# Finished results stored by another engine after the last load, and part of the last convolution's products taken earlier

**Trace summary.** How to read it: one execution, slowest core, us unless ns; L and a number is a source line. 1 busy time by engine, 2 the same in 40 slices (tenths; PEclk the granted TensorE clock), 3 DMA queues, 4 the chain that set the end, 5 groups by cost and what they waited for, 6 DMA issues and landing times.

```text
span 446.6 us, 7990 instructions; the slowest of 8 cores (440.9 to 446.6 us)
## 1 busy us (share of the span) xinstructions
PE 399.4 (89%) x3258; PEld 272.9 (61%) x3258; DVE 228.1 (51%) x501; ACT 147.6 (33%) x416; POOL 45.0 (10%) x84
## 2 busy tenths in 40 slices
PE   1985896999898959989989999949799999999987
PEld 1872673776666837857757668537654744754435
DVE  2589946909539148176264381974365064062221
ACT  1266833315132142142221321423264063061122
POOL 7018000000000000000000000700302020004000
PEclk9997998999998997998888888867788888888888
DMA  8999999999999999999999999999999999999910
GB/s 187 311 332 335 317 323 327 335 322 305 328 332 338 312 328 330 339 318 329 312 336 327 328 321 330 326 333 339 322 332 332 332 332 327 328 330 324 311 71 22
DMA packets 35781, 138.07 MB, mean 309 GB/s; under 512 B 4048, under 2 KB 4736, under 8 KB 35232
## 3 DMA queue, kind: packets, MB, share of 16 engines
q1 hardware_dynamic: 35408, 136.85, 94.0%
q0 software_dynamic: 272, 0.69, 0.4%
q10 hardware_dynamic: 64, 0.02, 0.1%
HBM read 136.49 MB, written 1.05 MB: 308 GB/s over the span
## 4 chain that ended last, share of the span: by engine, by line
PE 47%; DMA 32%; DVE 16%; ACT 2%; issue 2%; SPq 0%; DVEq 0%; ACTq 0%
DMA ring<-in_w_k 25%; PE pb L679 13%; PE pb L889 8%; PE pb L906 8%; DMA out_ring<-in_wout_w 5%; PE pb L739 4%; DVE acc L1398 3%; PE pb L933 3%; DMA x_sb<-in_x 2%; PE pb L730 2%; PE pb L963 2%; PE pb L939 2%; PE pb L664 2%; DVE xc L1311 1%; DVE xc L1294 1%
## 5 line engine op out<-in xcount | busy, mean ns | idle before, releaser
L739 PE MATMUL pb<-ring,xs 128*32 128x256 f32 x1024 | 70.7, 412 | 0.0
L1398 DVE SCALAR_TENSOR_TENSOR acc<-vT,consts,acc 128x528 f32<-128x528 f32 (+1 forms) x64 | 56.5, 883 | 1.7
L906 PE MATMUL pb<-out_ring,wfT 128*32 128x320 f32 x512 | 52.3, 507 | 0.4 <-DMA out_ring<-in_wout_w 0.4
L679 PE MATMUL pb<-fl_hi,w_hi 128*128 128x512 f32 (+1 forms) x176 | 45.4, 404 | 3.6 <-DVE o_sb L1417 1.2
L1386 DVE TENSOR_REDUCE st<-pb 80x4 f32<-80x512 f32 x8 | 5.5, 687 | 78.4 <-PE pb L710 78.4
L739 PEld LDWEIGHTS pb<-ring,xs 128*32 128x32 f32 x1024 | 30.1, 115 | 24.6 <-issue 6.9
L679 PE MATMUL pb<-fl_hi,ring_lo 128*128 128x512 f32 (+1 forms) x192 | 44.3, 375 | 0.0
L679 PEld LDWEIGHTS pb<-fl_hi,w_hi 128*128 128x128 f32 x176 | 32.7, 208 | 17.7 <-issue 8.9
L679 PE MATMUL pb<-fl_lo,w_hi 128*128 128x512 f32 (+1 forms) x176 | 41.1, 378 | 2.0 <-DVE fl_lo L1371 2.0
L679 PEld LDWEIGHTS pb<-fl_hi,ring_lo 128*128 128x128 f32 x192 | 35.4, 198 | 5.3
L1348 DVE TENSOR_TENSOR ring_lo<-ring,w_hi 128x1024 fp32r<-128x1024 f32 x22 | 26.7, 1222 | 22.6 <-ACT w_hi L1047 22.6
(11 more groups left out here) (211 smaller groups left out, 583.3 us busy)
## 6 DMA issues: line engine op xcount, KB each, us to landing
ring<-in_wv_w SPq DMA_DIRECT2D x128, 512.0 KB, 18.9
out_ring<-in_wout_w SPq DMA_DIRECT2D x63, 640.0 KB, 17.4
ring<-in_wqk_w SPq DMA_DIRECT2D x16, 512.0 KB, 18.7
ring<-in_w_k SPq DMA_DIRECT2D x8, 512.0 KB, 18.5
ring<-in_w_q SPq DMA_DIRECT2D x8, 512.0 KB, 18.4
ring<-in_w_v SPq DMA_DIRECT2D x8, 512.0 KB, 17.8
out_p<-in_wout_p SPq DMA_DIRECT2D x4, 1024.0 KB, 13.7
x_sb<-in_x SPq DMA_DIRECT2D x4, 512.0 KB, 8.8
```

What stands on the lines that cost most here:

```text
L679: ins = mm(o, w[:, f * D:f * D + D], t[:, f, :].rearrange("p (g t) -> p g t", t=GT)[:, :, tok], start=k == 0 and f == 0, stop=k == 2 and f ...
L739: ins = mm(banks[B_WV][WT * j:WT * j + WT, 0:256], xs[:, q % (2 * PER_HEAD), :], w[:, 256 * j:256 * j + 256], start=q == 0, stop=q == WVW - 1)
L906: ins = mm(banks[B_OW[i % 2]][WT * j:WT * j + WT, 0:OCOLS], wfT[:, (h % 2) * 4 + h // 2, :], w[:, OCOLS * j:OCOLS * j + OCOLS], start=h == ...
L1398: done(v.scalar_tensor_tensor(out=fo, in0=fi, scalar=consts[:, DWP + t:DWP + t + 1], in1=fo, op0=ALU.mult, op1=ALU.add))
```

**Old kernel.**

| | before |
|---|---|
| median of 3 runs | 445.9 us (444.28 to 446.73) |
| the profiled execution's own time | 448.3 us |
| its span on the slowest core, 7 | 446.6 us |
| span, mean clock: core 0, 2 | 440.9 us, 0.941; 443.4 us, 0.946 |
| span, mean clock: core 5, 7 | 445.5 us, 0.825; 446.6 us, 0.868 |
| TensorE (PE) busy, core 7 | 399.4 us, 89% |
| VectorE (DVE), ScalarE (ACT), GpSimd (POOL) busy | 51%, 33%, 10% |
| HBM read, written | 136.49 MB, 1.05 MB; 308 GB/s over the span |
| granted clock 418 to 430 us, core 5, core 7 | 1.00, 0.81 |
| last load lands, core 7, core 5 | 430.1 us (its first half), 432.0 us |
| last VectorE addition of core 7 begins | 443.38 us |

**Task.**

```python
# x: (32, 16, 64, 64)
...
wf = _merge(wf) @ Wout_w                 # 1024 -> 32*32*16 for each of the 4 windows
wfeat = wfeat + wf                       # wfeat: the patch branch, scaled
out = wfeat.reshape(b, WN, WN, WS, WS, C).transpose(0, 5, 1, 3, 2, 4).reshape(b, C, SZ, SZ)
y = out + x
...
def _L1_conv_ref(x, w1, b1, w2, b2):
    out = _conv2d_same(x, w1, b1)        # 3x3, 16 -> 16 channels, zero padding
    out = jax.nn.relu(out)
    out = _conv2d_same(out, w2, b2)
    return out + x
```

**Modification.** SyncE stores everything: once it has seen the last load land, it issues the pieces of the groups 1 to 7 one after the other, each after its own addition; GpSimd stores nothing. In group 7 TensorE takes part of the first convolution after head 5, before the last two heads: a product with a 32-row block of halo_z as weights and 384 columns opens the bank, then come the products that read only columns which are already complete (the column on the left of the group and those on the far side), five of them with 128 or 64 columns. Behind the last head the three products of the own rows have 256 columns instead of 384, and the two of the halo rows 320 and 256 instead of 384.

```diff
--- before.py
+++ after.py
@@ -379,7 +379,7 @@
         s_hzv = sem("halo_z_ready")
         s_c2 = sem("conv2_ready")
         s_fin = sem("result_ready")
-        s_st = [sem(f"result_stored{k}") for k in range(2)]
+        s_st = sem("result_stored")
         s_last_half = sem("first_columns_of_last_load")
 
         block = ctx.enter_context(nc.Block())
@@ -537,9 +537,11 @@
                 if n in OUT_P_AT:
                     out_p_load(OUT_P_AT.index(n))
                 out_ring_load(n)
-            for i in range(GROUPS - 2, GROUPS):
-                store(sp, s_st[0], i)
-            sp.wait_ge(s_st[0], 16 * (finished(GROUPS - 1) - finished(GROUPS - 3)))
+
+            sp.wait_ge(s_out_slot[(WOW - 1) % len(out_ring)], 16 * ((WOW - 1) // len(out_ring) + 1))
+            for i in range(1, GROUPS):
+                store(sp, s_st, i)
+            sp.wait_ge(s_st, 16 * finished(GROUPS - 1))
 
 
         @block.gpsimd
@@ -640,9 +642,6 @@
                     below = halo_y[32:64, cols, :].rearrange("p w (m y b) -> p w m y b", m=2, y=2)[:, :, :, 1, :]
                     done(gp.tensor_tensor(out=below, in0=below, in1=x_out[32:64, cols_in, :].rearrange("p w (m b) -> p w m b", m=2), op=ALU.add))
                 pool.sem_inc(s_res, 1)
-            for i in range(1, GROUPS - 2):
-                store(pool, s_st[1], i)
-            pool.wait_ge(s_st[1], 16 * finished(GROUPS - 3))
 
 
         @block.tensor
@@ -939,6 +938,46 @@
                     ins = mm(conv1_bank(i), toep[:, 0, k, :], flat(columns(halo_y, *whole(conv1_part(i)), shift)), start=False, stop=k == 4)
                 ins.then_inc(s_c1, 1)
 
+            def last_conv1_ready():
+
+
+                last = GROUPS - 1
+                col, stride, n, _ = conv1_part(last)
+                bank = banks[B_C1][:, 0:2 * n * RB].rearrange("p (h n k) -> p h n k", h=2, n=n)
+                pe.wait_ge(s_z, last)
+
+                def take(t, k, at, step, shift, start):
+                    v = t[:, 1 + col + shift + at:1 + col + shift + at + 1, :]
+                    src = bass.AP(v.tensor, v.offset, [v.ap[0], [stride * RB, 2], [step * RB, 2], [1, RB]])
+                    return mm(bank[:, :, at:at + step + 1:step, :], toep[:, 0, k, :], src, start=start, stop=False)
+
+                mm(conv1_bank(last), halo_z[96:P, 0:4, :].rearrange("p w r -> p (w r)"), flat(columns(halo_z, col, stride, 2, n, 0, slice(96, P))),
+                   start=True, stop=False)
+                take(y_sb, 0, 0, 1, -1, False)
+                take(y_sb, 2, n - 2, 1, 1, False)
+                take(y_sb, 1, 0, n - 1, 0, False)
+                mm(bank[:, :, 0, :], toep[:, 0, 3, :], flat(columns(halo_y, col, stride, 2, 1, -1)), start=False, stop=False)
+                take(halo_y, 4, n - 2, 1, 1, False)
+
+            def last_conv1_own_rows():
+
+                last = GROUPS - 1
+                col, stride, n, _ = conv1_part(last)
+                bank = conv1_bank(last)
+                pe.wait_ge(s_ya, last + 1)
+                for k in range(3):
+                    at = 2 - k
+                    mm(bank[:, :, at * RB:(at + GC) * RB], toep[:, 0, k, :], flat(columns(y_sb, col + at, stride, 2, GC, k - 1)), start=False, stop=False)
+
+            def last_conv1_halo_rows():
+
+                last = GROUPS - 1
+                col, stride, n, _ = conv1_part(last)
+                bank = conv1_bank(last)
+                pe.wait_ge(s_hyv, last + 1)
+                mm(bank[:, :, RB:n * RB], toep[:, 0, 3, :], flat(columns(halo_y, col + 1, stride, 2, n - 1, -1)), start=False, stop=False)
+                mm(bank[:, :, 0:GC * RB], toep[:, 0, 4, :], flat(columns(halo_y, col, stride, 2, GC, 1)), start=False, stop=True).then_inc(s_c1, 1)
+
             def conv1_beside(i):
 
                 at = whole(conv1_part(i))
@@ -1008,9 +1047,11 @@
                         conv2_own_rows(i - 1)
                     if h + sooner == 5 and i > 1:
                         conv2_halo_rows(i - 1)
+                    if h + sooner == 6 and sooner:
+                        last_conv1_ready()
             window_out_transpose(GROUPS - 1)
-            conv1_own_rows(GROUPS - 1)
-            conv1_halo_rows(GROUPS - 1)
+            last_conv1_own_rows()
+            last_conv1_halo_rows()
             conv1_beside(GROUPS - 1)
             last_conv2()
 
```

**Estimate beforehand.** Bound by the weight stream into out_ring on full-clock cores, by TensorE on a throttled one. Core 7's +0.6 us and core 5's -2.5 us bracketed the change, no change likeliest, on the faster side: 445.0 us, between 442.8 and 447.0.

**After the run.** Change in run time: -0.85%.

| | before | after |
|---|---|---|
| median, 13 runs each | 445.57 us | 442.15 us |
| ratio of the times | | 0.9915, 95% interval 0.9893 to 0.9937 |
| profiled execution: own time, span | 448.3, 446.6 us | 443.42, 441.6 us |
| spans of the cores | 440.9 to 446.6 us | 436.0 to 441.6 us |
| mean granted clock of the cores | 0.819 to 0.946 | 0.884 to 0.949 |

The change is faster by 0.85% (0.63 to 1.07%), or 3.8 us of the 445.9 us shown ahead. The profiled execution of before had one die at 0.82 to 0.87.

What follows compares the result with a forecast made beforehand.

Steps and rivals of the forecast that it cites:

- The stores' bytes delay the last loads by about 2 us: Core 5: GpSimd's six stores lay among the last loads, 0.4% of the span, 1.8 us; loads land about 2 us sooner.
- The early products cost 2.5 us at the full clock, mostly in a wait, and give 1.0 us back: Core 5, group 7: remaining 2 us of waiting covers most of 2.5 us of early products; 1.0 us back behind the heads.
- A core whose clock is held at 0.81 is bound by TensorE and gains nothing, +0.6 us: Core 7: last two heads end 1.7 us later, 1.1 us back behind them, sum +0.6 us; earlier loads can't help.
- 2.9 us forecast: Core 7, clock 0.81: six early products, 12 passes; clearing one 2 x 0.44 us, other five 2.0 us, together 2.9 us.
- The time falls between the held and the unheld core, with no change the likeliest: Whole kernel: slowest core decides, gain falls between cores 7 and 5; same 0.53, faster 0.36, slower 0.11.
- -2.5 us: Core 5, stream's end and behind: heads 1.5 us earlier, 1.0 us back behind them, sum -2.5 us.
- strongest counter-case: Whole kernel: unthrottled, stream-bound cores set the time in most executions, giving 443.2 us, over 0.5% faster; no separate chance given.
- The stores on SyncE end in time: Kernel's end: stores moved to SyncE end long before the last one is due; end behind the last addition stays.

**Why the prediction was wrong in size though right in direction.**

The main cause of the outcome: GpSimd stored 0.69 MB of finished results in the last 30 us of a weight stream that kept the DMA engines full (core 0: issued from 399.5 us on, the stream's end at 427.5 us), and these bytes put off the last loads, which nearly every core waits for (1.1 us or more from 385 us on, in 58 of the 64 core traces of the eight profiles). With only the stores moved behind the last load the kernel took 0.9929 of the time before (0.9905 to 0.9954); with GpSimd still storing, but only once the last load had landed, 0.9943 (0.9923 to 0.9963); with SyncE storing 0.56 MB ahead of the last loads 0.9990 (0.9970 to 1.0009). It is the place of the stores that counts, and not the engine or the queue that issues them. The last load landed 20.1 to 20.7 us after its issue in place of 22.7 to 22.9 us, and on one chip 2.5 to 2.9 us sooner in the span. Taking part of the last convolution earlier, the other half of the change, adds little: alone it left the time at 0.9985 (0.9959 to 1.0011), and the mean span of the eight cores over all executions counted, which scatters less than the time of the slowest, fell by 0.68 us, against 2.86 us with the stores alone moved.

Point by point:

- **The stores' bytes delay the last loads by about 2 us.** Right, and somewhat small. 0.69 MB or 0.4% of the span was read as 1.8 to 2 us; the landing of the last load moved by 2.0 to 2.9 us. The bytes at the stream's 325 GB/s are 2.1 us, and what makes the rest isn't shown.
- **The early products cost 2.5 us at the full clock, mostly in a wait, and give 1.0 us back.** Right in the terms: 2.15 us in the line, a wait of 1.9 us to hide them in (seen with the stores alone moved), 0.94 us less convolution behind the last head. By these terms they should give some 0.7 us, 0.16%. The time of the slowest core is too coarse to show it: with the products alone the ratio was 0.9985 (0.9959 to 1.0011), and on that chip the full change (0.9939) was not faster than the stores alone (0.9929). The mean span of the eight cores shows it with the products alone, 0.68 +- 0.36 us less (+- is twice the standard error), and barely in the full change beside the stores alone, 0.47 +- 0.45 us less.
- **A core whose clock is held at 0.81 is bound by TensorE and gains nothing, +0.6 us.** Not tested by a pair of runs. Of core 7 before, from which it was worked out, the last load landed at 430.9 us (first half) and 431.7 us, and not at 430.1 us. A second profile of the changed kernel had a core held at 0.81: it waited 0.24 us for loads, had 2.55 us of early products in its line (2.9 us forecast) and ended 3.6 us behind the next. Another core at 0.81 in the same execution ended among the rest.
- **The time falls between the held and the unheld core, with no change the likeliest.** This is the step that failed. The profile of before showed a die with a mean clock of 0.82 to 0.87, and its core 7 was last; the forecast gave such a core about half the weight, and so 445.0 us (-0.9 us) and a chance of 0.36 for faster. In 13 executions of the changed kernel no core had a mean clock below 0.88. In 49 executions of the kernel before on the two other chips, 8 had a core with a mean clock below 0.87, and in 5 of them such a core was the last. In the seven profiles taken behind that of before, only one has cores held at 0.81 to the end. The unheld, stream-bound core decides in most executions, for which the forecast had worked out -2.5 us. It named this as its strongest counter-case, at 443.2 us (445.9 - 2.5 is 443.4).
- **The size of that case, -2.5 us, was too small as well.** The full change gave 0.63 to 1.07% on the chip of the result (2.8 to 4.8 us) and 0.4 to 0.8% on a second (1.8 to 3.6 us). Where they overlap, 2.8 to 3.6 us, it is a little more than the 2.5 us forecast, and the mean span of the cores fell by 3.33 +- 0.35 us on the second. Part of it is the stream's end: 2.0 us were put down for it, and it moved by up to 2.9 us. Of the two cores with the same clock in the profiles of before and after, one gained 2.9 us, 1.9 us before the last transposes and 0.9 us in the convolution behind, and the other 7.2 us, so a single pair of profiles doesn't measure it. What made the first chip's 3.8 us isn't settled.
- **The stores on SyncE end in time.** Right: 3.15 us from the last addition to the end of the span before, 3.12 us after.

One explanation for the rest was tried and fell: that the early stores' waits let TensorE's granted clock drop to 0.50 (the 1.2 GHz level), which makes the three own-row products of a convolution take 2.93 us in place of 1.56 us. With those waits filled by idle products all cores kept the full clock from 404 to 416 us, and the time didn't move (1.0011, 0.9984 to 1.0037).

The Trainium skill, in "DMA: Bandwidth & Descriptors", section "Queues, rings and completion order", says that each DMA engine takes turns between the queues that have work for it, a packet at a time. The traces here agree with it: on core 0 GpSimd's stores of 128 KB, issued among the loads, landed after 7.6 us in the median, while the last load's halves took 22.3 us; with SyncE storing between the loads, in the load queue itself, such stores took 10.1 us in the median. A second queue lets a store pass the loads, but by this case's times its bytes put the loads off all the same.

**What to carry to other kernels.**

While a stream keeps the DMA engines full and the compute behind its end is the tail of the kernel, a transfer that nobody waits for costs time, here at least its bytes at the stream's rate (2.1 us for 0.69 MB); hold it back until the last load has landed, if the tail behind is long enough to hide it. A single profile is one sample of the clocks: before weighing a core at the full clock against one that is held lower, look at how often each comes last, and forecast for the common case. Work put into a wait is worth only what it removes behind the wait, less what of it doesn't fit in (here 0.94 us removed and 2.15 us put into a wait of 1.9 us, some 0.7 us). Where the time of the slowest core is too coarse for such a part, the mean span of all cores can still show it.

**What was not expected of the hardware.**

Waits of 1.3 to 2.2 us between heads were followed by a granted clock of 0.50 to 0.62, as the mean of four microseconds, in seven of eight cores of one profile, and yet keeping the clock up by idle products didn't change the time (1.0011, 0.9984 to 1.0037): the loads that come later set the pace, and a slower TensorE only used up its slack. SyncE was held for 13.7 us by five stores of 64 to 128 KB that it issued behind loads still under way in its queue, though the DMA engines of that core ran full meanwhile (a share of 0.99 to 1.01).
